# Two of the first weight chunks issued from ScalarE's queue, and VectorE casting each chunk's first columns

## The chip, the cores and the metric

The kernel runs on all eight cores of one Trainium2 chip. The 64 graphs of the batch are split by batch, eight graphs to a core; the cores don't talk to each other. The metric is device time in microseconds (us) of the slowest core. Before the change it is 123.13 us, the median of two runs (122.82 to 123.44).

## The reference, cut to what matters

Each graph has 128 tokens of 384 features and a 128 by 128 adjacency matrix. There are two layers (L = 2), then a residual and a layer norm without gain.

```
for l in range(L):
    m_left  = einsum('bsh,oh->bso', h, W_left[l])
    m_right = einsum('bsh,oh->bso', h, W_right[l])
    u_left  = einsum('bih,bjh->bij', h, m_left) / sqrt(384)
    u_right = einsum('bih,bjh->bij', h, m_right) / sqrt(384)
    u = u_left * (adj's upper triangle and diagonal) + u_right * adj's upper triangle, transposed
    e = exp(u) * adj
    attention = e / (sum(e, axis=2) + 1e-10)
    h = relu(layer_norm(attention @ (h @ W_lin[l].T + b_lin[l]), ln_a[l], ln_b[l]))
out = layernorm(x + h)
```

## The kernel before

A core's eight graphs are two groups of four, so that a group is 512 tokens (`TOK`). The features are kept on the partitions: x and the weights come in three chunks (`HC` = 3) of 128 features. Each float32 operand is split in two: a high part, which is the value cast to float32r, and a low part, which is the value less its high part. A product is three matmul passes: high by high, high by low, low by high. So nothing can be multiplied before the casts are done, and the third pass can't before the subtractions.

The program is written by hand, engine by engine. Each engine runs its list in order, and semaphores tie the lists together; there is no scheduler. The work at the start of the program is what the change touches:

- **SyncE's queue (SP)** issues all loads. The first six are the chunks of x for group 0 and of the left weights of layer 0, in turn: x 0, w 0, x 1, w 1, x 2, w 2 (lines 301 to 303). Then come the three chunks of the right weights (line 305), the linear weights, the bias and the rest. The left weights land in a buffer that the trace calls z (buffer 0), the right ones in z (buffer 1); x lands in x_in. An x chunk is 256 KB, a weight chunk 192 KB. Before line 315 SP waits until VectorE has made the low part of x 2.
- **VectorE (DVE)** makes the high parts of x (`first_x_high`, line 790), the low parts of x (`first_x_low`, line 794) and the low parts of the weights (`first_weights_low`, line 806). For chunk 0 alone it also casts the first 128 of the 384 weight columns (`first_columns_high`, line 799).
- **ScalarE (ACT)** loads its function table and then casts the weights' high parts (`first_weights_high`, line 576): columns 128 to 383 of chunk 0, and all 384 of the chunks after it.
- **TensorE (PE)** multiplies zeros six times (line 489) and then runs `project_first` (line 363): the left projection of group 0, the three chunks one after the other, in each of them three passes, and in each pass the three 128-column blocks of the output. These are 27 matmuls of 128x512. Behind them stands the right projection, `project` (lines 336 to 338), which writes c_bank, and then the rest of the program.

In `project_first` a chunk's first pass waits for the high part of x and of w, its second for the low part of x, its third for the low part of w. For chunks 1 and 2 the wait for w is for the whole cast by ACT.

Of the kernel before, what the change touches and what calls it, by code (L numbers as in the profile page):

```python
# [4 lines left out]
F32 = mybir.dt.float32  # L5
# [3 lines left out]
ACT = mybir.ActivationFunctionType  # L9
# [3 lines left out]
B, S, H, L = 64, 128, 384, 2  # L13
P = 128
G = 512 // S
NG = B // CORES // G
HC = H // P
# [13 lines left out]
LEFT, RIGHT, LIN = range(3)  # L31
# [5 lines left out]
DMA = 16  # L37
# [83 lines left out]
def build(nc, x_tok, x_feat, adj_pair, w_feat, b_lin, ln_feat, gain_in, offset_in, identity_in,  # L121
          triangles_in, out):
    ctx = ExitStack()
    with ctx:
        def sb(name, shape, dt=F32):
            return ctx.enter_context(nc.sbuf_tensor(name, shape, dt))
# [4 lines left out]
        def sem(name):  # L131
            return ctx.enter_context(nc.semaphore(name))
# [7 lines left out]
        gain = sb("gain", [P, H])  # L140
        offset = sb("offset", [P, H])
        half = sb("half", [P, 2])
        minus_half = sb("minus_half", [P, 2])

        w_hi = sb("w_hi", [P, L, KINDS, HC, H], F32R)
# [10 lines left out]
        m_lo = sb("m_lo", [P, HC, SIDES, TOK], F32R)  # L156
# [33 lines left out]
        def raw(buffer):  # L190
            flat = buffer[:].rearrange("p b h -> p (b h)")
            return flat[:, 0:HC * H].rearrange("p (c o) -> p c o", c=HC)

        raw_w = [[raw(z[0]), raw(z[1]), raw(hlin)], [raw(residual[0]), raw(residual[1]), raw(x_in[0])]]
# [5 lines left out]
        def place(key):  # L200
            return (tile + c_bank)[TILE_BANK[key]]
# [3 lines left out]
        w0_landed = [[sem(f"w0_landed{k}{c}") for c in range(HC)] for k in (LEFT, RIGHT)]  # L205
# [15 lines left out]
        w0_hi_done = sem("w0_hi_done")  # L221
# [20 lines left out]
        warm_zeros_set = sem("warm_zeros_set")  # L242
        x0_hi_done = sem("x0_hi_done")
        first_w_hi_done = sem("first_w_hi_done")
# [35 lines left out]
        def chunk(i):  # L280
            return slice(i * S, (i + 1) * S)
# [17 lines left out]
        @block.sync  # L299
        def _(sp):  # L300
            for c in range(HC):
                sp.dma_start(x_in[0][:, c], x_feat[0, :, c]).then_inc(x0_landed[c], DMA)
                sp.dma_start(raw_w[0][LEFT][:, c], w_feat[0, LEFT, :, c]).then_inc(w0_landed[LEFT][c], DMA)
            for c in range(HC):
                sp.dma_start(raw_w[0][RIGHT][:, c], w_feat[0, RIGHT, :, c]).then_inc(w0_landed[RIGHT][c], DMA)
            sp.dma_start(raw_w[0][LIN], w_feat[0, LIN]).then_inc(lin0_landed, DMA)
            sp.dma_start(bias[:], b_lin.partition_broadcast(P)).then_inc(bias_landed, DMA)
            sp.dma_start(triangles[:], triangles_in).then_inc(triangles_landed, DMA)
            sp.dma_start(adj[0][:], adj_pair[0]).then_inc(adj_landed[0], DMA)
            sp.dma_start(x_in[1][:], x_feat[1]).then_inc(x1_landed, DMA)  # L310
            sp.dma_start(adj[1][:], adj_pair[1]).then_inc(adj_landed[1], DMA)
            for k in (LEFT, RIGHT):
                sp.dma_start(raw_w[1][k], w_feat[1, k]).then_inc(w1_landed[k], DMA)
            sp.wait_ge(x0_lo_done, HC)
            sp.dma_start(raw_w[1][LIN], w_feat[1, LIN]).then_inc(w1_landed[LIN], DMA)
            sp.dma_start(identity[:], identity_in).then_inc(norm_consts_landed, DMA)
            sp.dma_start(ln_feature[:], ln_feat).then_inc(norm_consts_landed, DMA)
            sp.dma_start(gain[:], gain_in.partition_broadcast(P)).then_inc(norm_consts_landed, DMA)
            sp.dma_start(offset[:], offset_in.partition_broadcast(P)).then_inc(norm_consts_landed, DMA)
            sp.wait_ge(w1_lo_done, KINDS)  # L320
            for g in range(NG):
                sp.dma_start(residual[g][:], x_tok[g]).then_inc(residual_landed[g], DMA)

            for g, b in ((0, 0), (0, 2), (1, 0)):
                sp.wait_ge(result_done, g * G + b + 2)
                sp.dma_start(out[g, :, b:b + 2], residual[g][:, b:b + 2]).then_inc(stored, DMA)
            sp.wait_ge(result_done, LAYER1 - 1)
            sp.dma_start(out[1, :, 2], residual[1][:, 2]).then_inc(stored, DMA)
            sp.wait_ge(late_result_done, 1)
            sp.dma_start(out[1, :, 3], residual[1][:, 3]).then_inc(stored, DMA)  # L330
            sp.wait_ge(stored, DMA * 5)

        @block.tensor
        def _(pe):
# [9 lines left out]
            def project_first():  # L344

                for hc in range(HC):
                    x_high, x_low = ht_hi[0][:, hc, :], ht_lo[0][:, hc, :]
                    for part in range(3):
                        if part == 0:
                            pe.wait_ge(x0_hi_done, hc + 1)  # L350
                            if hc > 0:
                                pe.wait_ge(w0_hi_done, hc + 1)
                        elif part == 1:
                            pe.wait_ge(x0_lo_done, hc + 1)
                        else:
                            pe.wait_ge(w0_lo_done, hc + 1)
                        w = w_lo if part == 2 else w_hi
                        for t in range(HC):
                            if hc == 0 and part == 0 and t == 0:
                                pe.wait_ge(first_w_hi_done, 1)  # L360
                            if hc == 0 and part == 0 and t == 1:
                                pe.wait_ge(w0_hi_done, 1)
                            last = nc.tensor.matmul(place(("m", 0, t))[:], w[:, 0, LEFT, hc, chunk(t)],  # L363
                                                    x_low if part == 1 else x_high,
                                                    start=hc == 0 and part == 0,
                                                    stop=hc == HC - 1 and part == 2)
                            if hc == HC - 1 and part == 2:
                                last.then_inc(tile_full, 1)
# [119 lines left out]
            for _ in range(WARM_UP):  # L488
                nc.tensor.matmul(u_bank[0][:, 0], m_lo[:, 0, 0, 0:P], m_lo[:, 0, 0, 0:PAIR], start=True, stop=True)

            project_first()
            for t in range(HC, SIDES * HC):
                project(0, t)
# [77 lines left out]
        def _(act):  # L571
            def first_weights_high(kind, c):
                act.wait_ge(w0_landed[kind][c], DMA)

                columns = slice(P if (kind, c) == (LEFT, 0) else 0, H)
                nc.scalar.activation(w_hi[:, 0, kind, c, columns], raw_w[0][kind][:, c, columns], ACT.Copy)\
                  .then_inc(w0_hi_done, 1)

# [91 lines left out]
            def output(k):  # L670
# [3 lines left out]
                                     bias=out_shift[:, k:k + 1], scale=out_scale[:, k:k + 1])\  # L674
                  .then_inc(result_done, 1)

            first_weights_high(LEFT, 0)
            first_weights_high(LEFT, 1)
            first_weights_high(LEFT, 2)
            first_weights_high(RIGHT, 0)  # L680
            first_weights_high(RIGHT, 1)
# [105 lines left out]
        def _(dve):  # L787
            def first_x_high(c):
                dve.wait_ge(x0_landed[c], DMA)
                nc.vector.tensor_copy(ht_hi[0][:, c], x_in[0][:, c]).then_inc(x0_hi_done, 1)  # L790

            def first_x_low(c):
                dve.wait_ge(x0_hi_done, c + 1)
                nc.vector.tensor_tensor(ht_lo[0][:, c], x_in[0][:, c], ht_hi[0][:, c].bitcast(F32),
                                        ALU.subtract).then_inc(x0_lo_done, 1)

            def first_columns_high():
                dve.wait_ge(w0_landed[LEFT][0], DMA)
                nc.vector.tensor_copy(w_hi[:, 0, LEFT, 0, 0:P], raw_w[0][LEFT][:, 0, 0:P])\
                  .then_inc(first_w_hi_done, 1)  # L800

            def first_weights_low(kind, c):
                if (kind, c) == (LEFT, 0):
                    dve.wait_ge(first_w_hi_done, 1)
                dve.wait_ge(w0_hi_done, kind * HC + c + 1)
                nc.vector.tensor_tensor(w_lo[:, 0, kind, c], raw_w[0][kind][:, c],
                                        w_hi[:, 0, kind, c].bitcast(F32), ALU.subtract)\
                  .then_inc(w0_lo_done, 1)
# [219 lines left out]

            nc.vector.memset(m_lo[:, 0, 0, 0:PAIR].bitcast(F32), 0.0).then_inc(warm_zeros_set, 1)
            first_x_high(0)  # L1030
            first_columns_high()
            first_x_low(0)
            first_weights_low(LEFT, 0)
            first_x_high(1)
            first_x_low(1)
            first_weights_low(LEFT, 1)
            first_weights_low(LEFT, 2)
            first_x_high(2)
            first_x_low(2)
            first_weights_low(RIGHT, 0)  # L1040
            first_weights_low(RIGHT, 1)
            first_weights_low(RIGHT, 2)
# [259 lines left out]
```

## Time and profile before

| | us |
|---|---|
| median of two runs | 123.13 (122.82 to 123.44) |
| the profiled execution, its own time | 122.88 |
| its slowest core (6), span of the trace | 121.1 |
| spans of all cores | 120.0 to 121.1 |
| PE busy on core 6 | 109.0 (90%) |
| DVE busy | 88.3 (73%) |
| ACT busy | 63.9 (53%) |
| DMA engines of the core, share of the span | 30% |

The profile is that of core 6, the slowest. The span is from the first to the last instruction on that core; 1.8 us of the execution's time lie outside it. In the rows of the timeline, equal neighbouring instructions are merged: the first number is the start, the second how long the merged piece lasts, and xN is how many there are. The ends of matmuls are modelled and neighbours overlap, so PE's rate is read from one start to the next.

### The profile page before, as it was taken

To read this page: it belongs to the slowest core of one execution; us is meant where nothing else is said; L and a number is where in the kernel's file an instruction comes from. 1 tells how busy PE (TensorE), PEld (TensorE's weight loads), DVE (VectorE), ACT (ScalarE), POOL (GpSimd) and SP (SyncE) were. 2 spreads that over 40 slices of the span, in tenths; PEclk is the share of its full clock that TensorE was granted. 3 is DMA by queue.
4 is the path that set the end of the run, shared out by engine and by line. 5 is a ranking of instruction groups with operands and counts; after the bars stand their busy time and mean duration, and the time that the engine had idled before them with its cause. 6 is when DMAs were issued, how large, how long until landed. Compare 5 with 4: busy or idle time off the path is not lost.

```text
span 121.1 us, 1787 instructions; the slowest of 8 cores (120.0 to 121.1 us)
## 1 busy us (share of the span) xinstructions
PE 109.0 (90%) x638; PEld 100.4 (83%) x638; DVE 88.3 (73%) x229; ACT 63.9 (53%) x132; POOL 10.3 (9%) x25
## 2 busy tenths in 40 slices
PE   5399999999999999999999999999999999999100
PEld 4377888999888889999888889999999999997000
DVE  0556659728989789798878552469698879997971
ACT  4116455224673649485633376272853247699940
POOL 3000000000002110000001200000022000322330
PEclk9999999999999999999999999999999999999975
DMA  4999999978000000006910000000000000002143
GB/s 97 183 289 345 319 347 291 249 140 88 21 0 0 0 0 5 0 3 170 286 63 0 5 0 0 0 0 0 5 0 0 0 3 5 0 27 103 74 186 130
DMA packets 4184, 10.40 MB, mean 86 GB/s; under 512 B 592, under 2 KB 2128, under 8 KB 4176
## 3 DMA queue, kind: packets, MB, share of 16 engines
q1 hardware_dynamic: 4176, 10.29, 30.1%
q8 instruction: 5, 0.08, 0.3%
q14 instruction: 3, 0.02, 0.1%
HBM read 8.72 MB, written 1.57 MB: 85 GB/s over the span
## 4 chain that ended last, share of the span: by engine, by line
PE 88%; DVE 3%; DMA 3%; issue 1%; POOL 1%; POOLq 0%; ACT 0%; SPq 0%; DVEq 0%
PE tile L336 17%; PE tile L337 17%; PE tile L338 17%; PE tile L363 8%; PE u_bank L336 5%; PE u_bank L338 5%; PE u_bank L337 5%; DMA z<-w_feat_dram 3%; PE c_bank L473 2%; PE c_bank L467 2%; PE c_bank L470 2%; PE tile L484 2%; PE c_bank L337 2%; PE c_bank L338 2%; PE c_bank L336 2%
## 5 line engine op out<-in xcount | busy, mean ns | idle before, releaser
L337 PE MATMUL tile<-ht_lo,w_hi 128*128 128x512 f32 (+1 forms) x72 | 24.3, 337 | 0.0
L336 PE MATMUL tile<-ht_hi,w_hi 128*128 128x512 f32 (+1 forms) x72 | 24.2, 336 | 0.0
L338 PE MATMUL tile<-ht_hi,w_lo 128*128 128x512 f32 (+1 forms) x72 | 24.2, 336 | 0.0
L336 PE MATMUL tile<-w_hi,ht_hi 128*128 128x384 f32 x48 | 16.4, 342 | 0.0
L338 PE MATMUL tile<-w_hi,ht_lo 128*128 128x384 f32 x48 | 16.1, 335 | 0.0
L337 PE MATMUL tile<-w_lo,ht_hi 128*128 128x384 f32 x48 | 16.1, 335 | 0.0
L338 PEld LDWEIGHTS tile<-ht_hi,w_lo 128*128 128x128 f32 x72 | 13.6, 189 | 1.5
L336 PEld LDWEIGHTS tile<-ht_hi,w_hi 128*128 128x128 f32 x72 | 13.6, 189 | 1.2
L337 PEld LDWEIGHTS tile<-ht_lo,w_hi 128*128 128x128 f32 x72 | 13.6, 189 | 1.2
L336 PE MATMUL u_bank<-m_hi,ht_hi 128*128 128x256 f32 x48 | 13.8, 288 | 0.0
L607 ACT ACTIVATE m_hi<-tile 128x512 fp32r<-128x512 f32 x15 | 8.7, 595 | 9.5 <-PE tile L338 7.8
L338 PE MATMUL u_bank<-m_hi,ht_lo 128*128 128x256 f32 x48 | 13.6, 283 | 0.0
L337 PE MATMUL u_bank<-m_lo,ht_hi 128*128 128x256 f32 x48 | 13.6, 282 | 0.0
L869 DVE TENSOR_TENSOR m_lo<-tile,m_hi 128x512 fp32r<-128x512 f32 x15 | 10.0, 684 | 3.2 <-ACT m_hi L607 2.9
L625 ACT ACTIVATE hlin_hi<-hlin 128x384 fp32r<-128x384 f32 x14 | 7.2, 518 | 5.9 <-DVE hlin L888 5.9
L336 PEld LDWEIGHTS u_bank<-m_hi,ht_hi 128*128 128x128 f32 x48 | 9.1, 191 | 0.2 <-DVE m_lo L876 0.2
L338 PEld LDWEIGHTS u_bank<-m_hi,ht_lo 128*128 128x128 f32 x48 | 9.2, 191 | 0.0
L337 PEld LDWEIGHTS u_bank<-m_lo,ht_hi 128*128 128x128 f32 x48 | 9.2, 191 | 0.0
L914 DVE COPY_PREDICATED u_bank<-triangles,u_bank 128x256 f32<-128x256 uint32 (+1 forms) x9 | 3.6, 398 | 7.6 <-PE u_bank L338 7.5
L337 PEld LDWEIGHTS tile<-w_lo,ht_hi 128*128 128x128 f32 x48 | 9.0, 188 | 0.1
L336 PEld LDWEIGHTS tile<-w_hi,ht_hi 128*128 128x128 f32 x48 | 9.0, 188 | 0.1
L338 PEld LDWEIGHTS tile<-w_hi,ht_lo 128*128 128x128 f32 x48 | 9.0, 188 | 0.0
(101 smaller groups left out, 221.0 us busy)
## 6 DMA issues: line engine op xcount, KB each, us to landing
residual<-x_tok_dram SPq DMA_DIRECT2D x2, 768.0 KB, 6.3
z<-w_feat_dram SPq DMA_DIRECT2D x6, 192.0 KB, 6.7
residual<-w_feat_dram SPq DMA_DIRECT2D x2, 576.0 KB, 15.6
out_dram<-residual SPq DMA_DIRECT2D x3, 384.0 KB, 2.5
adj<-adj_pair_dram SPq DMA_DIRECT2D x2, 512.0 KB, 11.4
x_in<-x_feat_dram SPq DMA_DIRECT2D x3, 256.0 KB, 5.5
x_in<-x_feat_dram SPq DMA_DIRECT2D x1, 768.0 KB, 12.2
hlin<-w_feat_dram SPq DMA_DIRECT2D x1, 576.0 KB, 8.5
```

The lines of the kernel that those rows point to most:

```text
L336: nc.tensor.matmul(dst, lhs_hi, rhs_hi, start=first, stop=False)
L337: nc.tensor.matmul(dst, lhs_hi, rhs_lo, start=False, stop=False)
L338: return nc.tensor.matmul(dst, lhs_lo, rhs_hi, start=False, stop=last)
L363: last = nc.tensor.matmul(place(("m", 0, t))[:], w[:, 0, LEFT, hc, chunk(t)], x_low if part == 1 else x_high, start=hc == 0 and part == 0, ...
L467: nc.tensor.matmul(dst, att_hi[:, b], hlin_hi[:, b, :], start=True, stop=False)
L470: nc.tensor.matmul(dst, att_lo[:, b], hlin_hi[:, b, :], start=False, stop=False)
L473: nc.tensor.matmul(dst, att_hi[:, b], hlin_lo[:, b, :], start=False, stop=True)\
L484: last = nc.tensor.transpose(place(key)[:, chunk(b)], z[g][:, b, chunk(hc)], identity[:])
L607: nc.scalar.activation(m_hi[:, t % HC, t // HC, :], place(key)[:], ACT.Copy)\
L625: nc.scalar.activation(hlin_hi[:, b, 0:H], source, ACT.Copy).then_inc(hlin_hi_done, 1)
L869: nc.vector.tensor_tensor(m_lo[:, t % HC, t // HC, :], place(key)[:], m_hi[:, t % HC, t // HC, :].bitcast(F32), ALU.subtract)\
L914: nc.vector.copy_predicated(u[:, :, LEFT], triangles[:, RIGHT].bitcast(U32).unsqueeze(1).to_broadcast([P, k1 - k0, S]), u[:, :, RIGHT]).th ...
```

## The change

Chunks 1 and 2 of the left weights are no longer issued by SP. ScalarE issues them, after its table load and after a new activation of one column (`table_scratch`, input the zeros that DVE sets), which stands there so that the table load comes first. On DVE `first_columns_high` now runs for all three chunks, and ScalarE casts only columns 128 to 383 of each left chunk. PE waits for the first columns ahead of a chunk's first matmul and for ScalarE's part ahead of its second. On DVE, the high part of x 2, the first columns of w 2 and the low part of x 2 now stand ahead of the low part of w 2.

```diff
@@ SyncE
             for c in range(HC):
                 sp.dma_start(x_in[0][:, c], x_feat[0, :, c]).then_inc(x0_landed[c], DMA)
-                sp.dma_start(raw_w[0][LEFT][:, c], w_feat[0, LEFT, :, c]).then_inc(w0_landed[LEFT][c], DMA)
+
+                if c == 0:
+                    sp.dma_start(raw_w[0][LEFT][:, c], w_feat[0, LEFT, :, c]).then_inc(w0_landed[LEFT][c], DMA)
@@ TensorE, project_first
                         if part == 0:
                             pe.wait_ge(x0_hi_done, hc + 1)
-                            if hc > 0:
-                                pe.wait_ge(w0_hi_done, hc + 1)
...
-                            if hc == 0 and part == 0 and t == 0:
-                                pe.wait_ge(first_w_hi_done, 1)
-                            if hc == 0 and part == 0 and t == 1:
-                                pe.wait_ge(w0_hi_done, 1)
+                            if part == 0 and t == 0:
+                                pe.wait_ge(first_w_hi_done, hc + 1)
+                            if part == 0 and t == 1:
+                                pe.wait_ge(w0_hi_done, hc + 1)
@@ ScalarE
-                columns = slice(P if (kind, c) == (LEFT, 0) else 0, H)
+                columns = slice(P if kind == LEFT else 0, H)
...
+            act.wait_ge(warm_zeros_set, 1)
+            nc.scalar.activation(table_scratch[:], m_lo[:, 0, 0, 0:1].bitcast(F32), ACT.Copy)
+            for c in range(1, HC):
+                act.dma_start(raw_w[0][LEFT][:, c], w_feat[0, LEFT, :, c]).then_inc(w0_landed[LEFT][c], DMA)
             first_weights_high(LEFT, 0)
@@ VectorE
-            def first_columns_high():
-                dve.wait_ge(w0_landed[LEFT][0], DMA)
-                nc.vector.tensor_copy(w_hi[:, 0, LEFT, 0, 0:P], raw_w[0][LEFT][:, 0, 0:P])\
+            def first_columns_high(c):
+                dve.wait_ge(w0_landed[LEFT][c], DMA)
+                nc.vector.tensor_copy(w_hi[:, 0, LEFT, c, 0:P], raw_w[0][LEFT][:, c, 0:P])\
                   .then_inc(first_w_hi_done, 1)
...
             first_x_high(1)
+            first_columns_high(1)
             first_x_low(1)
             first_weights_low(LEFT, 1)
+            first_x_high(2)
+            first_columns_high(2)
+            first_x_low(2)
             first_weights_low(LEFT, 2)
-            first_x_high(2)
-            first_x_low(2)
```

The start of DVE's list before, from the zeros for TensorE's first multiplications to the low parts of the weights (x_in to ht is x, z to w is the weights):

```order
L1029 MEMSET m_lo 128x256
L790 CAST ht_hi<-x_in 128x512
L799 CAST w_hi<-z 128x128
L794 TENSOR_TENSOR ht_lo<-x_in,ht_hi 128x512
L806 TENSOR_TENSOR w_lo<-z,w_hi 128x384
L790 CAST ht_hi<-x_in 128x512
L794 TENSOR_TENSOR ht_lo<-x_in,ht_hi 128x512
L806 TENSOR_TENSOR w_lo<-z,w_hi 128x384 x2
L790 CAST ht_hi<-x_in 128x512
L794 TENSOR_TENSOR ht_lo<-x_in,ht_hi 128x512
L806 TENSOR_TENSOR w_lo<-z,w_hi 128x384 x3
```

The same stretch of DVE's list now:

```order
L1035 MEMSET m_lo 128x256
L796 CAST ht_hi<-x_in 128x512
L805 CAST w_hi<-z 128x128
L800 TENSOR_TENSOR ht_lo<-x_in,ht_hi 128x512
L812 TENSOR_TENSOR w_lo<-z,w_hi 128x384
L796 CAST ht_hi<-x_in 128x512
L805 CAST w_hi<-z 128x128
L800 TENSOR_TENSOR ht_lo<-x_in,ht_hi 128x512
L812 TENSOR_TENSOR w_lo<-z,w_hi 128x384
L796 CAST ht_hi<-x_in 128x512
L805 CAST w_hi<-z 128x128
L800 TENSOR_TENSOR ht_lo<-x_in,ht_hi 128x512
```

Two casts of 128 columns came in, one in each of chunks 1 and 2, ahead of the low part of x; and the low part of w 2, which stood ahead of all work on x 2, moved behind it.

The start of ScalarE's list before, from its table load to the first copies of the projection's results:

```order
L570 UNCONDITIONAL_BRANCH
L576 ACT_TABLE_LOAD
L576 ACTIVATE w_hi<-z 128x256
L576 ACTIVATE w_hi<-z 128x384 x5
L607 ACTIVATE m_hi<-tile 128x512 x3
```

And now:

```order
L571 UNCONDITIONAL_BRANCH
L680 ACT_TABLE_LOAD
L680 ACTIVATE table_scratch<-m_lo 128x1
L682 DMA z<-w_feat_dram 128x384 x2
L577 ACTIVATE w_hi<-z 128x256 x3
L577 ACTIVATE w_hi<-z 128x384 x3
L608 ACTIVATE m_hi<-tile 128x512 x3
```

The activation of one column and the two issues stand between the table load and the first cast, and the casts of chunks 1 and 2 of the left weights became 256 columns wide.

## Rows read from the trace of the kernel before

**Rows 1.** Span and mean granted TensorE clock, fastest and slowest core.

```profile
core 0: 120.0 us, clock 0.978
...
core 6: 121.1 us, clock 0.981
```

**Rows 2.** All waits of PE in core 6's whole span, from the list of waits.

```profile
PE tile L363 <- DVE w_hi L799: 2.1, 1, 2.1
PE u_bank L489 <- DVE m_lo L1029: 1.2, 1, 1.2
```

**Rows 3.** Timeline of PE, core 6: start, duration, engine, line, operation, count.

```profile
4.91 1.62 PE L363 MATMUL tile<-ht_hi,w_hi 128*128 128x512 f32 x3 [2.08 <-DVE w_hi L799]
...
8.89 1.49 PE L363 MATMUL tile<-ht_hi,w_hi 128*128 128x512 f32 x3
10.17 1.15 PE L363 MATMUL tile<-ht_lo,w_hi 128*128 128x512 f32 x3
11.16 0.86 PE L363 MATMUL tile<-ht_hi,w_lo 128*128 128x512 f32 x3
11.85 0.86 PE L363 MATMUL tile<-ht_hi,w_hi 128*128 128x512 f32 x3
...
14.14 0.39 PE L337 MATMUL c_bank<-ht_lo,w_hi 128*128 128x512 f32 x1
```

**Rows 4.** Timeline of PE, core 0, the fastest.

```profile
4.45 1.62 PE L363 MATMUL tile<-ht_hi,w_hi 128*128 128x512 f32 x3 [1.62 <-DVE w_hi L799]
...
8.43 1.08 PE L363 MATMUL tile<-ht_hi,w_hi 128*128 128x512 f32 x3
9.35 0.86 PE L363 MATMUL tile<-ht_lo,w_hi 128*128 128x512 f32 x3
...
13.02 0.39 PE L337 MATMUL c_bank<-ht_lo,w_hi 128*128 128x512 f32 x1
```

**Rows 5.** Timeline of DVE, core 6.

```profile
3.66 0.43 DVE L790 CAST ht_hi<-x_in 128x512 fp32r<-128x512 f32 x1 [2.54 <-DMA x_in<-x_feat_dram]
4.54 0.23 DVE L799 CAST w_hi<-z 128x128 fp32r<-128x128 f32 x1 [0.45 <-DMA z<-w_feat_dram]
...
7.21 0.43 DVE L790 CAST ht_hi<-x_in 128x512 fp32r<-128x512 f32 x1 [1.38 <-DMA x_in<-x_feat_dram]
...
8.31 0.56 DVE L806 TENSOR_TENSOR w_lo<-z,w_hi 128x384 fp32r<-128x384 f32 x1
...
11.16 0.69 DVE L794 TENSOR_TENSOR ht_lo<-x_in,ht_hi 128x512 fp32r<-128x512 f32 x1
```

**Rows 6.** Timeline of ACT, core 6.

```profile
0.73 1.28 ACT L576 ACT_TABLE_LOAD   x1 [0.73 <-PEq L1286]
4.54 0.42 ACT L576 ACTIVATE w_hi<-z 128x256 fp32r<-128x256 f32 x1 [2.53 <-DMA z<-w_feat_dram]
7.75 0.53 ACT L576 ACTIVATE w_hi<-z 128x384 fp32r<-128x384 f32 x1 [2.79 <-DMA z<-w_feat_dram]
9.67 0.53 ACT L576 ACTIVATE w_hi<-z 128x384 fp32r<-128x384 f32 x1 [1.39 <-DMA z<-w_feat_dram]
```

**Rows 7.** Timeline of SP's queue, core 6: issues of w 1, of w 2, and a later one.

```profile
2.11 0.43 SPq L303 DMA_DIRECT2D z<-w_feat_dram  x1
...
3.06 0.43 SPq L303 DMA_DIRECT2D z<-w_feat_dram  x1
...
4.96 0.74 SPq L306 DMA_DIRECT2D hlin<-w_feat_dram  x1
```

**Rows 8.** Core 6 from 1 to 2 us: busy times, PEclk, DMA share, GB/s.

```profile
1.00:2.00 1.00, 0.82 (x4) 0.82 (x5) 0.13 (x1) 1.00 (x1) 0.46 (x3) 1.00 0.30 49
```

**Rows 9.** Timeline of ACT, core 5: its cast of w 1.

```profile
8.02 0.52 ACT L576 ACTIVATE w_hi<-z 128x384 fp32r<-128x384 f32 x1 [3.52 <-DMA z<-w_feat_dram]
```

**Rows 10.** Timeline of PE, core 5: the first pass of chunk 1.

```profile
8.69 0.93 PE L363 MATMUL tile<-ht_hi,w_hi 128*128 128x512 f32 x3
```

**Rows 11.** Timeline of PE, core 3: the first pass of chunk 2.

```profile
11.12 0.96 PE L363 MATMUL tile<-ht_hi,w_hi 128*128 128x512 f32 x3 [0.23 <-DVE ht_hi L790]
```

More of the change, by code:

```diff
@@ L142, in build @@
         half = sb("half", [P, 2])
+        table_scratch = sb("table_scratch", [P, 1])
         minus_half = sb("minus_half", [P, 2])
@@ L795, in first_x_low @@
                                         ALU.subtract).then_inc(x0_lo_done, 1)
-            def first_columns_high():
-                dve.wait_ge(w0_landed[LEFT][0], DMA)
-                nc.vector.tensor_copy(w_hi[:, 0, LEFT, 0, 0:P], raw_w[0][LEFT][:, 0, 0:P])\
+            def first_columns_high(c):
+                dve.wait_ge(w0_landed[LEFT][c], DMA)
+                nc.vector.tensor_copy(w_hi[:, 0, LEFT, c, 0:P], raw_w[0][LEFT][:, c, 0:P])\
                   .then_inc(first_w_hi_done, 1)
             def first_weights_low(kind, c):
-                if (kind, c) == (LEFT, 0):
-                    dve.wait_ge(first_w_hi_done, 1)
+                if kind == LEFT:
+                    dve.wait_ge(first_w_hi_done, c + 1)
                 dve.wait_ge(w0_hi_done, kind * HC + c + 1)
@@ L1030, in _ @@
             first_x_high(0)
-            first_columns_high()
+            first_columns_high(0)
             first_x_low(0)
```

## The prediction

> **What bounds the kernel now.** I read the spans of the cores first, then PE's waits, then the timelines of the first 14 us engine by engine. The time is that of the slowest core, core 6 at 121.1 us, while core 0 takes 120.0 [rows 1]. On core 6 the whole list of PE's waits holds two entries: 1.2 us before the multiplications by zeros, and 2.1 us before the first real matmul, which waits for DVE's cast of the first 128 columns of w 0 [rows 2]. From there on PE runs without a gap that the list shows. So after 4.91 us an earlier load, or a faster cast, can bring nothing on this core unless it lets that first matmul start earlier or makes PE's rate higher.
>
> The two ends of the spread over the cores show how the start turns into the total. The same early matmul of the right projection starts at 14.14 on core 6 [rows 3] and at 13.02 on core 0 [rows 4]. To the end of the span it is 107.0 us on both (121.1 - 14.14 and 120.0 - 13.02). The total is therefore this start plus 107.0, and the whole difference of 1.1 us between the cores arises in `project_first`.
>
> There it has two parts. Core 0 starts 0.46 us earlier (4.45 against 4.91). And PE's rate changes on the way: on core 6 three matmuls take 1.28 us from start to start (8.89 to 10.17), later 0.69 us (11.16 to 11.85) [rows 3]. That is 0.427 and 0.23 us for 512 columns, the first PE's lower level of 1.2 GHz, the second near its upper one of 2.4 GHz. The column of the granted clock doesn't show it, it reads 1.00 already from 1 to 2 us [rows 8], so the durations decide. Each matmul at the low level costs 0.197 us more. On core 6 the first twelve are all slow, and the next three take 0.99 us (10.17 to 11.16), which is 1.5 slow ones: 13.5 slow, and the rise at about 10.8 us. On core 0 it is nine, and (0.92 - 0.69) / 0.197 = 1.2 of the next three [rows 4]: 10.2 slow, the rise at about 8.9. The difference, 3.3 x 0.197 = 0.65, and the 0.46 of the start make the 1.1. The slowest core is the one with a late start and a late rise. Ahead of either rise PE had worked without a gap from its first matmul on.
>
> **The change part by part.** The profiled execution took 122.88 us, 0.25 less than the median of 123.13; I sum against it and add 0.25.
>
> *The first matmul's start.* It needs x 0 (landed at 3.66), w 0 (landed at 4.54) and DVE's cast of 0.23 us [rows 5]. Both loads keep their place in SP's queue, ahead of everything, so nothing starts earlier; a gain is excluded here. A loss is not. ACT's table load ends at 2.01 us (0.73 + 1.28) [rows 6]. The one-column activation isn't in the trace of before; it costs between nothing and the 0.42 us of the 256-column cast [rows 6], and I take 0.2, since a cast of 128 columns takes DVE 0.23. Then w 1 is issued at about 2.2 to 2.4, against 2.11 before, and w 2 about 0.47 later, at about 2.8, against 3.06 [rows 7]. How long after an issue do bytes flow? The first issue is at 0.73, and from 1 to 2 us the DMA engines are busy for 0.30 of the time [rows 8], so it is about 1 us. From about 3.3 us on, w 1 can take engine time from w 0, which landed at 4.54. In one queue w 1 and two x chunks stood behind w 0; in two it may go beside it. The bounds: 0 if w 0's bytes are served first, and 0.88 us if all of w 1 went first, since w 0, of the same size, took 0.88 beyond x 0 (3.66 to 4.54) [rows 5]. I take 0.2, near the lower end, because a large part of the time up to 4.54 is over before w 1's bytes can come. A start later by d, with the rise where it was, costs only 0.23 / 0.427 = 0.54 d, because what is lost is slow time: 0.1 us. Both ends: 0 and 0.88 (the rise moving along).
>
> *Chunk 1.* PE needs it at 8.89 [rows 3]. Before, x 1 lands at 7.21, w 1 at 7.75, and ACT's cast of 0.53 ends at 8.28 [rows 5, 6], so 0.6 us are to spare. Now DVE casts the first columns in 0.23 instead: ready at 7.98 if w 1 lands where it did. That is 0.3 us more of a reserve that isn't used. If the queues share, x 1 lands last: in one queue 448 KB (x 1 and w 1) were there at 7.75; taken in turns, x 1 is complete after 512 KB, and x 2 with w 2, 448 KB, took from 7.75 to 9.67 [rows 6], so that is 7.75 + 64 x 1.92 / 448 = 8.02. With casts of 0.43 and 0.23 it is ready at 8.7. Still before 8.89. Cost 0 either way on the slowest core, hidden by the slow matmuls of chunk 0. If that cover is gone, as on a core with an early rise, each tenth late costs a tenth. Core 5 shows such a case: w 1 is cast from 8.02 to 8.54 [rows 9], and PE goes on at 8.69 [rows 10].
>
> *The low parts.* The low part of x 1 now follows the cast of w's columns: 7.98 + 0.69 = 8.67, needed at 10.17; that of w 1 at 9.23, needed at 11.16 [rows 3]. Cost 0.
>
> *Chunk 2.* Before, DVE made the low part of w 2 before it took x 2, and the low part of x 2 was done at 11.85 [rows 5], for a pass that starts at about 12.55 (11.85 + 0.69). Now the chain starts when w 2 is there (9.67) [rows 6]: columns to 9.9, low x to 10.6, low w to 11.15. The first pass needs it at 11.85. On core 6 no gain, since PE wasn't waiting. On core 3 it waited 0.23 us for the cast of x 2 [rows 11]; there it gains that, but core 3 isn't the slowest.
>
> *ACT and SP.* ACT's additions lie in its idle time of 2.53 us between table load and first cast [rows 6]: 0.2 + 2 x 0.47 = 1.1 us, and 1.7 if an issue takes the 0.74 of SP's longest one here [rows 7]; so done by 3.7 at the latest. Behind them waits the cast of w 0 at 4.54: cost 0; were the cover gone, PE's second matmul would wait. ACT's two narrower casts save 0.11 us each, where nobody waits. On SP two issues fall out, so x 2 goes out 0.47 us earlier and everything behind it 0.95 earlier, down to the wait at line 315. No one on PE waits for these [rows 2].
>
> *Sum:* 122.88 + 0.1 = 122.98, and with 0.25 for the median, **123.2 us**: no change that can be measured. What a measurement of this kernel can tell from no change is about 2%, here 2.5 us.
>
> **The rivals.**
> - *The queues are shared in earnest.* w 0 lands up to 0.88 us later, and the rise comes later too. Start and rise move together by 0.8: 123.13 + 0.8 = 123.9. For it: w 0 takes longer on core 6 than x 0 did, so the engines are already loaded. Against it: w 1 is issued 0.1 to 0.3 us later than before. The Trainium skill, "DMA: Bandwidth & Descriptors", section "Queues, rings and completion order", says that a DMA engine takes turns between the queues that have work, packet by packet, which is this rival's mechanism; no row here shows two loading queues.
> - *Slower by over 2%: chunk 1 comes too late.* From w 1 landing after 8.5 (8.89 less the 0.37 from landing to first matmul, 4.54 to 4.91), PE stops in the slow stretch. If the rise is put off beyond the block by that gap, the 13.5 matmuls that were fast cost 0.197 each: 2.7 us, 125.8. Below 8.5 nothing is lost. For it: w 1 needs 5.6 us from its issue already (2.11 to 7.75) [rows 6, 7]. Against it: the gap must come and take the rise with it, and sharing speeds w 1 up.
> - *Faster, a little.* x 1 and x 2 stand in front on SP's queue, DVE no longer holds x 2 back, and in an execution whose slowest core is one that waited like core 3 or 5, 0.2 to 0.5 us come back: 122.7. Against it: on core 6 PE never waited.
>
> **How the numbers follow.** Forecast 0.66, queues shared in earnest 0.16, a little faster 0.12, chunk 1 too late 0.06. The first three span 122.7 to 123.9; with the 0.3 us by which the two runs stand off their median, the range is 122.3 to 124.2, and it leaves the last rival out. Faster by over 2% would need an earlier first matmul, which nothing brings: 0.01. Slower by over 2%: 0.05, the last rival where it comes in full. Within 2%: 0.94.
>
> **What would show it.** The first matmul on the slowest core should start between 4.9 and 5.2 (as before plus 0 to 0.2), with w 0's landing telling the rivals apart: beyond 5.0 queues are shared in earnest. w 1 and x 1 should both be there by 8.1, with no wait of PE at 8.9. From the start of the second right matmul to the end it should be 107.0 again. DVE's cast of x 2 should come ahead of the low part of w 2, and the waits on cores like 3 and 5 shrink. I am wrong if PE's list of waits on the slowest core gets an entry in chunk 1 or 2, or if the first matmul starts before 4.4.

## The result and the profile after

The changed kernel takes 124.70 us (median, 124.28 to 125.11) against 123.13 before (122.82 to 124.12). The ratio is 1.0121, with a 95% interval of 1.0096 to 1.0145: slower by 1.2%, clear of noise, and outside the predicted range of 122.3 to 124.2. The profiled execution took 124.91 us, 2.03 more than the profiled one of before. One remark for all numbers below: in some executions the cores of one die show a lower granted clock and the time is several per cent longer; ratios leave these out, a median or a highest time may contain them.

Core 6 is again the slowest. The spans of the cores, from the first and the last instruction of each:

```profile
core 0: 122.6 us, clock 0.979
...
core 2: 120.6 us, clock 0.979
...
core 6: 123.1 us, clock 0.981
core 7: 120.6 us, clock 0.975
```

The list of PE's waits in core 6's whole span still has two entries, as in [rows 2]; the one before the first real matmul grew from 2.1 to 4.4 us:

```profile
PE tile L364 <- DVE w_hi L805: 4.4, 1, 4.4
PE u_bank L490 <- DVE m_lo L1035: 1.2, 1, 1.2
```

The timeline of PE on core 6, which answers to [rows 3]:

```profile
7.25 1.62 PE L364 MATMUL tile<-ht_hi,w_hi 128*128 128x512 f32 x3 [4.42 <-DVE w_hi L805]
...
11.23 1.48 PE L364 MATMUL tile<-ht_hi,w_hi 128*128 128x512 f32 x3
12.51 0.92 PE L364 MATMUL tile<-ht_lo,w_hi 128*128 128x512 f32 x3
13.26 0.86 PE L364 MATMUL tile<-ht_hi,w_lo 128*128 128x512 f32 x3
...
16.23 0.39 PE L340 MATMUL c_bank<-ht_lo,w_hi 128*128 128x512 f32 x1
```

From 16.23 to the end of the span it is 106.9 us, against 107.0 before. So all of the loss is ahead of it: 16.23 - 14.14 = 2.09 us. The first matmul starts 2.34 later (7.25 against 4.91), and 12.3 matmuls are slow instead of 13.5 (twelve, and (0.75 - 0.69) / 0.197 = 0.3 of the next three), which gives 1.2 x 0.197 = 0.24 back.

Why the first matmul is late stands in the timelines of DVE and of the queues on core 6, to be held against [rows 5, 6, 7]:

```profile
0.73 1.28 ACT L680 ACT_TABLE_LOAD   x1 [0.73 <-PEq L1294]
...
1.17 0.43 SPq L306 DMA_DIRECT2D z<-w_feat_dram  x1
1.17 0.86 ACTq L682 DMA_DIRECT2D z<-w_feat_dram  x2
...
2.02 0.20 ACT L680 ACTIVATE table_scratch<-m_lo 128x1 f32<-128x1 f32 x1
```

```profile
3.88 0.43 DVE L796 CAST ht_hi<-x_in 128x512 fp32r<-128x512 f32 x1 [2.75 <-DMA x_in<-x_feat_dram]
6.88 0.23 DVE L805 CAST w_hi<-z 128x128 fp32r<-128x128 f32 x1 [2.57 <-DMA z<-w_feat_dram]
```

x 0 landed about where it did (3.88 against 3.66), w 0 at 6.88 against 4.54. And ScalarE did not issue behind its table load: its two issues went out at 1.17 us, at the same moment as SP's issue of w 0, while the table load ran until 2.01 and the activation ahead of them in the program began at 2.02. What held them was only the semaphore that the activation waits for, set by DVE's memset at 1.12.

Over the eight cores w 0 came in two clusters: ready at 4.7, 4.9, 5.1 and 5.4 us on four, at 6.6 (twice), 6.75 and 6.9 on the others. Two cores of the first cluster end about where those of before did, at 120.6 (core 2, whose first matmul starts at 5.08, and core 7). The other two end at 121.6 and 121.7: core 1 has a late start for its cluster and a late rise, and on core 5 x 1 and w 1 come only at 9.6 to 9.7 and PE waits 0.82 us for them. The three slowest cores, at 122.6 to 123.1, are all of the second cluster, and since the slowest core makes the time, it does.

### The profile page after: what moved, and what is told of

The parts are those of the page before. It is cut to its first block, busy times and chain, and to the rows that moved or that the text cites. A ratio compares the mean times of both kernels' runs of the same rounds, so it can differ in the third digit from the quotient of the medians.

```text
span 123.1 us, 1792 instructions; the slowest of 8 cores (120.6 to 123.1 us)
## 1 busy us (share of the span) xinstructions
PE 108.9 (88%) x638; PEld 100.3 (81%) x638; DVE 88.4 (72%) x231; ACT 63.8 (52%) x133; POOL 10.3 (8%) x25
## 3 DMA queue, kind: packets, MB, share of 16 engines
HBM read 8.72 MB, written 1.57 MB: 84 GB/s over the span
## 4 chain that ended last, share of the span: by engine, by line
PE 86%; DMA 5%; DVE 3%; issue 1%; POOL 1%; POOLq 0%; ACT 0%; SPq 0%; DVEq 0%
PE tile L340 17%; PE tile L339 17%; PE tile L341 17%; PE tile L364 7%; PE u_bank L339 5%; PE u_bank L341 5%; PE u_bank L340 5%; DMA z<-w_feat_dram 5%; PE c_bank L474 2%; PE c_bank L468 2%; PE c_bank L471 2%; PE tile L485 2%; PE c_bank L341 2%; PE c_bank L339 2%; PE c_bank L340 2%
```

## The experiments

Sixteen kernels were run. All times are medians; "before" is the kernel before on the same chip.

**Which half of the change costs.** First the casts alone, with all loads on SP as before:

```diff
-                if c == 0:
-                    sp.dma_start(raw_w[0][LEFT][:, c], ...)
+                sp.dma_start(raw_w[0][LEFT][:, c], ...)
@@ ScalarE: without the one-column activation and its two issues
```

> All six first loads issued by SP in the old order; VectorE's and ScalarE's casts and TensorE's waits as in the change. Theory Q (the time was lost because w 1 and w 2, issued by ScalarE at 1.17 us and not at 2.3, take engine time from w 0): first matmul on the slowest core at 4.9 again, 123.1 us, at best 0.2 less. Rival C (the casts and the new order on VectorE cost the time): 124.5 or more. Rival T (a second queue costs by itself, whenever it is used): 123.1, as Q.

Measured: 123.46 us, ratio 0.9985 (0.9949 to 1.0022). Then the queue alone:

```diff
@@ the kernel before
+            act.wait_ge(warm_zeros_set, 1)
+            nc.scalar.activation(table_scratch[:], m_lo[:, 0, 0, 0:1].bitcast(F32), ACT.Copy)
+            for c in range(1, HC):
+                act.dma_start(raw_w[0][LEFT][:, c], ...)
@@ SyncE: only chunk 0 of the left weights
```

> Only the queue part: ScalarE issues w 1 and w 2 behind the one-column activation, casts and order on VectorE as before. Theory Q: w 0 lands between 4.7 and 6.9 us, 124.7 us. Rival C: 123.1. Rival T: 124.7.

Measured: 125.01 us, ratio 1.010 (1.0041 to 1.016), with w 0 at 4.6 to 4.7 us on three cores and at 5.4 to 7.4 on five. The queue is the whole loss; the casts and the new order on DVE show neither a cost nor a gain. Rival C falls.

The casts-only kernel also shows how far w 0 can vary with one queue: it was ready at 3.9 to 5.3 us over the cores, against 4.1 to 4.6 in the one profile of before. Its latest, core 5:

```profile
5.35 0.23 DVE L800 CAST w_hi<-z 128x128 fp32r<-128x128 f32 x1 [1.34 <-DMA z<-w_feat_dram]
```

**The issue time that the prediction had assumed.**

```diff
@@ the changed kernel
-            nc.scalar.activation(table_scratch[:], ..., ACT.Copy)
+            nc.scalar.activation(table_scratch[:], ..., ACT.Copy).then_inc(table_ready, 1)
+            act.wait_ge(table_ready, 1)
             for c in range(1, HC):
                 act.dma_start(raw_w[0][LEFT][:, c], ...)
```

> The changed kernel, but ScalarE waits for a semaphore that the one-column activation sets before it issues w 1 and w 2, so that they go out at about 2.3 and 2.8 us, where the prediction had put them. Theory Q: most of w 0 is through by then, w 0 lands by 5.2 at the latest, 123.2 to 123.7 us. Rival T: 124.7, w 0 as late as in the change. If w 0 lands as late as in the change, the prediction's 0.2 us for sharing was wrong even for its own issue time.

Measured: 125.06 us, ratio 1.0112 (1.0074 to 1.015). The issues went out at 2.25 us, and w 0 was on time on all eight cores (4.3 to 4.9). The part of my step on w 0 thus holds at its own issue time, its cost being nearly nothing. But the time is as bad, by another way. The timelines of core 5, the slowest, for ACT and then PE:

```profile
2.25 0.86 ACTq L685 DMA_DIRECT2D z<-w_feat_dram  x2
4.50 0.42 ACT L578 ACTIVATE w_hi<-z 128x256 fp32r<-128x256 f32 x1 [2.27 <-DMA z<-w_feat_dram]
9.59 0.42 ACT L578 ACTIVATE w_hi<-z 128x256 fp32r<-128x256 f32 x1 [4.68 <-DMA z<-w_feat_dram]
```

```profile
7.57 1.48 PE L365 MATMUL tile<-ht_hi,w_lo 128*128 128x512 f32 x3
9.97 1.62 PE L365 MATMUL tile<-ht_hi,w_hi 128*128 128x512 f32 x3 [0.92 <-DVE w_hi L808]
11.39 1.48 PE L365 MATMUL tile<-ht_lo,w_hi 128*128 128x512 f32 x3
12.66 1.48 PE L365 MATMUL tile<-ht_hi,w_lo 128*128 128x512 f32 x3
13.95 1.03 PE L365 MATMUL tile<-ht_hi,w_hi 128*128 128x512 f32 x3
```

w 1 landed at 9.0 to 9.7 us on the eight cores (7.3 to 8.0 before), PE stood before chunk 1, and on the three slowest cores, after waits of 0.78 to 0.92 us, it then ran at its lower level until 13.5 to 14.5 us. That is the prediction's slow rival in a smaller size. It isn't what every core did: on cores 1, 4, 6 and 7 the wait was 0.90 to 1.00, but the upper level had come already in the last pass of chunk 0, and it was still there behind the wait. Core 4:

```profile
7.54 1.14 PE L365 MATMUL tile<-ht_hi,w_lo 128*128 128x512 f32 x3
9.57 0.95 PE L365 MATMUL tile<-ht_hi,w_hi 128*128 128x512 f32 x3 [0.90 <-DVE w_hi L808]
```

**Why w 1 is late there.** To the held kernel this adds one wait:

```diff
@@ SyncE
+            sp.wait_ge(w0_landed[LEFT][1], DMA)
             for c in range(HC):
                 sp.dma_start(raw_w[0][RIGHT][:, c], ...)
```

> The kernel with the held issue, and besides SP waits for w 1 before it issues the right weights, so that only x 1 and x 2 stand beside w 1 and w 2. In the held kernel w 1 landed at 9.2 to 9.7 us and TensorE waited for it. Theory S (the engines take turns, so SP's later transfers go ahead of w 1): w 1 lands by 8.3, no wait in chunk 1, 123.4 us. Rival U (a transfer from ScalarE's queue is late for another reason, for instance a slow start of that queue): w 1 at 9.2 or later, 125 us.

Measured: w 1 at 8.0 to 8.8 us, about 0.9 earlier than in the held kernel. The transfers that SP issues later do delay it, as theory S has it, but they are not all of it: by 8.3 it was there on two cores only, and what holds it besides stays open. The time is no answer here, 126.6 us (1.0255, 1.0211 to 1.0299), since now the right weights and the linear weights behind them are late; on core 3, the slowest, PE waits for both (`c_bank` and L822):

```profile
PE tile L341 <- DVE w_lo L822: 2.8, 1, 2.8
PE tile L366 <- DVE w_hi L809: 1.8, 1, 1.8
PE u_bank L492 <- DVE m_lo L1039: 1.2, 1, 1.2
PE c_bank L341 <- DVE w_lo L816: 0.5, 1, 0.5
```

**What a gap in the slow stretch costs, with one queue.** Casts as in the change, but SP issues x 0, w 0, x 1, x 2, w 1, w 2:

```diff
@@ SyncE
+            for c in range(1, HC):
+                sp.dma_start(raw_w[0][LEFT][:, c], ...)
             for c in range(HC):
                 sp.dma_start(raw_w[0][RIGHT][:, c], ...)
```

> Casts and waits as in the change, but one queue: SP issues x 0, w 0, x 1, x 2, w 1, w 2. w 1 stands behind x 2 and should land at about 8.5 to 9 us, w 0 at 4.1 to 4.6 as before. Theory G (a gap of TensorE in the slow stretch puts the clock's rise off, and that is what the held kernel paid): gaps of 0.3 to 0.8 us, the rise on some cores after 12 us, 124 to 124.8 us. Rival H (a gap costs only itself, halved, as the slow time is lost): 123.4 us.

Measured: 124.71 us, ratio 1.012 (1.0086 to 1.0153). A late chunk 1 costs as much without a second queue. The cores differ by their gap. Core 0, then core 4, the slowest:

```profile
9.16 1.58 PE L366 MATMUL tile<-ht_hi,w_hi 128*128 128x512 f32 x3 [0.20 <-DVE w_hi L803]
10.58 0.87 PE L366 MATMUL tile<-ht_lo,w_hi 128*128 128x512 f32 x3
...
9.50 1.62 PE L366 MATMUL tile<-ht_hi,w_hi 128*128 128x512 f32 x3 [0.81 <-DVE w_hi L803]
10.92 1.48 PE L366 MATMUL tile<-ht_lo,w_hi 128*128 128x512 f32 x3
12.20 1.48 PE L366 MATMUL tile<-ht_hi,w_lo 128*128 128x512 f32 x3
13.48 1.14 PE L366 MATMUL tile<-ht_hi,w_hi 128*128 128x512 f32 x3
```

After a wait of 0.20 us the upper level is there from 10.58 on; after 0.81 it comes only past 13.5, and on cores 3 and 7 of this run (0.60 and 0.82) only past 13. But core 1, with the longest wait of all, has the upper level right behind it:

```profile
9.93 0.94 PE L366 MATMUL tile<-ht_hi,w_hi 128*128 128x512 f32 x3 [0.88 <-DVE w_hi L803]
10.70 0.85 PE L366 MATMUL tile<-ht_lo,w_hi 128*128 128x512 f32 x3
```

Counted over all kernels: on the cores where PE has no wait, or only one of up to 0.5 us, behind its first real matmul, about 14 matmuls at most run at the lower level. The six cores with 17 to 20 matmuls at the lower level (2, 3 and 5 of the held kernel, 3, 4 and 7 of this one) all had a wait of 0.60 to 0.92 us in chunk 1 ahead of the rise. Two more with such a wait (core 1 here, core 5 of the changed kernel with 0.82) had the upper level at once. So a gap ahead of the rise can cost far more than itself, and the slowest core is one where it does: rival H falls, and theory G holds for six of eight cores. Why it didn't on the other two stays open; the length of the wait doesn't tell them apart.

**What on the second queue delays w 0.** Only w 2 goes there, w 1 is back on SP:

```diff
@@ the changed kernel
-            for c in range(1, HC):
+            for c in range(2, HC):
                 act.dma_start(raw_w[0][LEFT][:, c], ...)
@@ SyncE: c < 2 in place of c == 0
```

> The changed kernel, but w 1 is back on SP and only w 2 is issued by ScalarE (at 1.17 us, beside w 0): half of the bytes on the second queue. Theory Q (bytes beside w 0 delay it): w 0 lands half as late as in the change, 4.5 to 5.7 us, 123.8 to 124.3 us. Rival T (a second queue in use costs by itself): w 0 as late as in the change, up to 6.9, 124.7 us.

Measured: 124.70 us, ratio 1.0118 (1.0094 to 1.0143). Half the bytes cost the same. w 0 is ready at 4.6 to 4.9 on four cores and at 6.2 to 6.9 on four: the same two clusters, here core 6, then core 7:

```profile
4.57 0.23 DVE L805 CAST w_hi<-z 128x128 fp32r<-128x128 f32 x1 [0.46 <-DMA z<-w_feat_dram]
...
6.93 0.23 DVE L805 CAST w_hi<-z 128x128 fp32r<-128x128 f32 x1 [2.47 <-DMA z<-w_feat_dram]
```

Next, the same with SP's first two issues swapped:

```diff
@@ SyncE, chunk 0
-    sp.dma_start(x_in[0][:, 0], ...); sp.dma_start(raw_w[0][LEFT][:, 0], ...)
+    sp.dma_start(raw_w[0][LEFT][:, 0], ...); sp.dma_start(x_in[0][:, 0], ...)
```

> Only w 2 is issued by ScalarE, at 1.17 us, but SP issues w 0 first (0.73) and x 0 second (1.17), so that x 0 shares its moment with w 2. Theory I: w 0 lands by 4.1, x 0 between 4.6 and 6.9. Rival B, or any rule on w 0's own buffer or place: w 0 late as well. Time about 124.7 us by either, because x 0 and w 0 are both needed first.

Measured: 125.07 us, ratio 1.0163 (1.0116 to 1.0211). Core 6, ACT's cast of w 0 and DVE's of x 0:

```profile
3.51 0.42 ACT L578 ACTIVATE w_hi<-z 128x256 fp32r<-128x256 f32 x1 [1.28 <-DMA z<-w_feat_dram]
```

```profile
6.15 0.43 DVE L797 CAST ht_hi<-x_in 128x512 fp32r<-128x512 f32 x1 [5.02 <-DMA x_in<-x_feat_dram]
```

Now w 0 is there by 3.3 to 3.6 on every core, and x 0 comes at 4.6 to 6.9. It is not w 0 that suffers but whatever stands second on SP when ScalarE issues at 1.17. What SP issued 0.44 us ahead isn't touched. Two runs moved the issue in time, both with w 2 alone. Half a microsecond later, behind a second memset of DVE:

```diff
-            act.wait_ge(warm_zeros_set, 1)
-            nc.scalar.activation(table_scratch[:], ..., ACT.Copy)
+            act.wait_ge(late_zeros_set, 1)      # set by a 128x384 memset of VectorE
             for c in range(2, HC):
```

> As the kernel in which only w 2 is issued by ScalarE, but the issue waits for a second memset of VectorE and goes out at about 1.7 us, half a microsecond after SP has issued w 0 and beside SP's issue of x 1. Theory I (what delays w 0 is an issue at the same moment on both queues, 1.17 us): w 0 lands at 4.1 to 4.9 on every core, x 1 is late instead, up to 9 us, 123.2 to 124.5 us. Rival B (what is in flight on a second queue delays w 0): w 0 still beyond 5.5 us on some cores, 124.5 us. The table load moves behind the issue and ends by 3.5 us, ahead of w 0.

Measured: the issue went out at 1.57, w 0 was ready at 3.9 to 4.9 on all cores, and x 1 came at 6.8 to 9.2 (6.4 to 7.2 before). On core 3 that made a gap of 1.93 us, three matmuls at the upper level behind it and then the lower level until after 13 us: 124.81 us, ratio 1.0133 (1.0093 to 1.0173), above what I had expected. And at once, without wait or activation:

```diff
-            act.wait_ge(warm_zeros_set, 1)
-            nc.scalar.activation(table_scratch[:], ..., ACT.Copy)
             for c in range(2, HC):
```

> Only w 2 is issued by ScalarE, at once, at 0.73 us, beside SP's issue of x 0 and 0.44 us ahead of w 0. Theory I: x 0 is the late one (beyond 5 us on some cores), w 0 lands after it or close to it. Rival B: x 0 hardly moves since w 2 is half through by then, w 0 is late as in the change. Both give 124 to 125 us; what lands late tells them apart.

Measured: 125.05 us, ratio 1.014 (1.0093 to 1.0187). Issued at 0.73, w 2 makes both late: x 0 at 4.1 to 5.1, w 0 at 4.8 to 7.2. Theory I is the nearer one, with x 0 beyond 5 us on four cores and w 0 behind it, but w 0 came as late as rival B had it. Together: a transfer on the second queue delays what SP issues at its moment and later.

In the last of this group w 0 itself changed queue:

```diff
@@ the kernel before
+            act.dma_start(raw_w[0][LEFT][:, 0], ...)   # ScalarE, at once
@@ SyncE: c > 0 only
```

> The kernel before, but w 0 alone is issued by ScalarE, at once (0.73 us), and all else by SP in the old order. Two queues are in use from the start, but only one transfer stands beside w 0 at a time: first x 0, then x 1. Theory Q: w 0 starts 0.44 us earlier and shares with x 0, both land at about 4.0 to 4.6, 122.8 to 123.3 us. Rival T: w 0 at 5 us or later, 124 us or more.

Measured: 124.23 us, ratio 1.0041 (1.0007 to 1.0076). Issued 0.44 us earlier, w 0 was there by 4.3 to 4.8 on five cores but at 5.5 to 6.1 on three. An earlier issue on the other queue was no earlier landing. The likely reason, not tried by itself, is that the x chunks now go beside it; x 0 was late too, at 4.1 to 5.0.

**Bytes or mere use.** Casts only, and ScalarE issues a transfer at 1.17 us that nobody needs early:

```diff
+            act.wait_ge(warm_zeros_set, 1)
+            nc.scalar.activation(table_scratch[:], ..., ACT.Copy)
+            act.dma_start(ln_feature[:], ln_feat).then_inc(norm_consts_landed, DMA)
```

> The casts-only kernel (all first loads on SP); ScalarE issues, behind the one-column activation, only the layer norm's constants of 3 KB (24 bytes a partition), at 1.17 us beside SP's issue of w 0. Theory N (the use of the second queue at that moment delays w 0, whatever its size): w 0 beyond 5.5 us on some cores, 124.7 us. Rival M (the bytes and packets beside it matter): w 0 at 4.1 to 5.1 us, 123.1 to 123.4 us.

> The same with the identity matrix, 64 KB (512 bytes a partition), a third of w 2. Theory N: 124.7 us as with w 2. Rival M: a third of the delay of w 2's 192 KB, w 0 up to 5.3 us, 123.4 to 123.7 us. If 3 KB does nothing and 64 KB costs as much as 192 KB, a number of packets or their share decides and not the bytes.

Measured: 122.96 us with 3 KB (0.9986, 0.9955 to 1.0017) and 123.05 with the 64 KB of the identity matrix (0.9999, 0.9962 to 1.0036). Mere use of the queue shows no cost; theory N falls. But the bytes don't count in proportion either. One row by kernel, from the casts of all eight cores, shows a step; KB is what SP had issued up to that transfer plus what ScalarE had put beside it (for w 2 alone 192):

| transfer | KB | ready at, us |
|---|---|---|
| w 0, before | 448 | 4.1 to 4.6 |
| w 0, casts only | 448 | 3.9 to 5.1 on seven cores, 5.3 on one |
| w 0, 64 KB beside it | 512 | 4.3 to 5.0 on seven cores, 5.7 on one |
| w 0, w 2 beside it | 640 | 4.6 to 4.9 on four, 6.2 to 6.9 on four |
| w 0, the change | 832 | 4.7 to 5.4 on four, 6.6 to 6.9 on four |
| x 1, before | 704 | 6.4 to 7.2 |

Between 5.4 and 6.2 little lands: 7 of the 288 landings of x 0 and w 0 that the eight cores of all 18 kernels show, with 19 still later. With one queue and the old order, w 0 was never later than 5.4. The windows of core 6 before the change show a dip there (last two columns: busy share of the DMA engines and GB/s):

```profile
2.50:3.50 1.00, 0.33 (x2) 0.03 (x1) 0.00 (x0) 0.00 (x0) 0.00 (x0) 1.00 1.05 289
...
4.50:5.50 1.00, 0.59 (x2) 0.53 (x3) 0.96 (x3) 0.42 (x1) 0.00 (x0) 1.00 0.60 130
...
6.50:7.50 1.00, 1.00 (x4) 0.81 (x3) 0.29 (x1) 0.00 (x0) 0.00 (x0) 1.00 1.00 324
```

The mean over the eight cores is 338, 232, 118, 209 and 263 GB/s for the five windows from 2.5 to 7.5 us; with w 2 on ScalarE it is 307, 309, 103, 244 and 251. In every other kernel too the window from 4.5 to 5.5 is the lowest of the five, at 74 to 173, but for the one with w 2 issued at once (213, next to the lowest). The engines don't stand still in it: before the change they are busy for 0.56 to 0.90 of it, and move a third of what they move from 2.5 to 3.5. Before the change x 0 and w 0 are just through when the dip comes, on every core. With 192 KB more beside it, w 0 is pushed into the dip on half of the cores and lands behind it. This reading joins all rows of the table, but no run moved the dip or took it away, so it is argued and not shown; what makes the dip wasn't tried and stays open.

**Can the clock's rise be had earlier?** Since the slowest core before is one with a late rise, the zeros were lengthened: 12 on the kernel before, then 12, 15 and 18 with the casts.

```diff
-WARM_UP = 6
+WARM_UP = 12
```

> The kernel before with 12 multiplications by zeros instead of 6, so that TensorE works from 1.2 us to about 4.2 and hardly stands before its first real matmul. If the rise of the clock depends on work without a gap ahead of it (theory G), it comes 1 to 3 us earlier, 5 to 10 matmuls fewer are slow, and 122 us or less results. If zeros don't count or the rise has another cause: 123.1. If they run into the first matmul: up to 0.2 more.

> The casts-only kernel with 12 multiplications by zeros. With 12 zeros alone TensorE's fast cores waited for chunk 1 (8.1 to 9.0 us) and for the cast of x 2 (up to 11.9 us). The new order on VectorE takes x 2 at about 9. If these waits set the slowest core: 122.3 to 122.7 us, 0.4% to 0.9% under the kernel before. If the slowest core is still one with a late rise: 122.9 to 123.2.

> The casts-only kernel with 15 multiplications by zeros, ending at about 4.75 us (12 end at 4.11). With 12, cores whose gap before the first real matmul was 0.2 to 0.4 us had the fast level by 5.5 to 6 us, those with 0.7 to 0.8 only after 8.5. Theory G (the gap puts the rise off): with gaps under 0.3 nearly all cores are fast by 7 us, the slowest core is then set by chunk 1's landing (8 to 9 us) and chunk 2's (10 us), 122.0 to 122.5 us. If the rise has nothing to do with the gap: slowest core as before, 122.9 to 123.3.

> The same with 18, ending at about 5.4 us: no gap on nearly any core, but the first real matmul starts up to 0.8 us later. Since landings then bound the fast cores, the late start costs nothing there: 122.0 to 122.5 us by theory G, 123.3 to 123.6 if the gap doesn't matter.

Measured: ratios 0.9976 (0.9949 to 1.0003), 0.9986 (0.9959 to 1.0013), 0.9983 (0.9943 to 1.0023) and 0.9962 (0.9907 to 1.0016): none is shown to be faster. That more zeros bring the rise forward is shown, though: with 18 no core waits between the zeros and the first matmul, and all eight are fast by 8 us, where the rise came at 8.4 to 10.8 before. What a wait there does is mixed. With 12 zeros alone, cores 0 and 6, which waited 0.23 and 0.36 us, were fast by 5.7; cores 1 and 5, with 0.73 and 0.81, only past 8.5; but cores 7 and 2, with 0.83 and 1.39, were fast from their first matmul on. Core 5, then core 7:

```profile
4.92 1.62 PE L363 MATMUL tile<-ht_hi,w_hi 128*128 128x512 f32 x3 [0.81 <-DVE w_hi L799]
...
4.94 0.93 PE L363 MATMUL tile<-ht_hi,w_hi 128*128 128x512 f32 x3 [0.83 <-DVE w_hi L799]
```

Core 3 of the run with 18:

```profile
5.19 1.48 PE L363 MATMUL tile<-ht_hi,w_hi 128*128 128x512 f32 x3
6.47 0.96 PE L363 MATMUL tile<-ht_lo,w_hi 128*128 128x512 f32 x3
7.27 0.84 PE L363 MATMUL tile<-ht_hi,w_lo 128*128 128x512 f32 x3
8.95 0.92 PE L363 MATMUL tile<-ht_hi,w_hi 128*128 128x512 f32 x3 [0.84 <-DVE w_hi L800]
```

PE is through chunk 0 early and then waits 0.84 us for w 1, which lands at 8.6. Where 18 zeros bring the second right matmul to 12.7 to 13.5 us over the cores, it was 13.0 to 14.1 before: the slow matmuls were covering the loads, and without them the landing of chunk 1 is the bound (five of the eight cores wait for it, 0.41 to 1.19 us). Two executions took 122.2 and 122.3 us, below any of before, but over all of them the interval contains 1.

## Why the prediction was wrong

*What bounds the kernel* held: the total is the start of the early right matmul plus 107 us on nearly every core of both kernels (106.8 to 107.3 after), and the difference between cores is made of the first start and the number of slow matmuls.

*The first matmul's start* is the step that failed, in three places. It put ScalarE's issues behind the table load, at 2.2 to 2.4 us; they went out at 1.17. It gave sharing 0.2 us, with 0.88 as the upper bound; the start moved by 2.34, and the prediction's own sign for queues shared in earnest, w 0 beyond 5.0, came. The bound assumed that 192 KB beside w 0 can cost no more than 192 KB took; it left out that the engines' rate isn't even in time, which the gap between w 0 (4.54) and x 1 (7.21) in the rows of before could have told. And it took the rise as fixed (0.54 of the delay): it moved from 10.8 to 12.6, and the delay cost 2.09 of 2.34, or 0.89.

The issue time wasn't the only error. With it as assumed, the time was 125.06, because the step on *chunk 1* fails there. It had x 1 as the last to land, at 8.02, and w 1 earlier; w 1 landed at 9.0 to 9.7. In that step I gave the second queue its turn against x 1 and x 2 only, and not against all that SP issues behind them; holding these back gave 0.9 of the 1.7 us, and the rest stays open.

*The low parts, chunk 2, ACT and SP*: the casts alone give 0.9985 (0.9949 to 1.0022), so the casts' cost of nothing holds. DVE's casts of x 2 came ahead of the low part of w 2 as foreseen, and nobody on the slowest core gained.

*The rivals.* The shared queues were the right mechanism for the change itself, with a price of 0.8 us where 1.6 was measured (124.70 less 123.13) and a chance of 0.16. So the direction was seen and the price was half of the true one. The Trainium skill, "DMA: Bandwidth & Descriptors", section "Queues, rings and completion order", says that the engines take turns between queues. The runs agree with it so far as one transfer of 192 KB on the second queue (w 0 up to 6.9 us) did what two did (up to 6.9); they don't show the turns themselves. The slow rival, a gap that takes the rise along, is what the held kernel and the late chunk 1 on one queue showed, at 1.1% and 1.2% and not the 2% it was priced at, since not every matmul behind the gap stayed slow. The Trainium skill, same page, section "Issuing engines are not separate DMA queues", says that a second issuing engine saves only the time of the issue. SP's later transfers did go out earlier here (the right weights at 2.58 us, not 3.53), no core gained by it, and the time rose by 1.2%.

## What to carry to other kernels

Two transfers that the first instruction needs are best left alone at the head: here a load of 192 KB, needed 4 us later or more, cost over 1% when it was issued beside them on another queue, while 64 KB showed no cost. Before pricing a delay by bytes, look at when transfers land: where little lands for a while, a small push can cost that whole while. And a gap of TensorE before its clock has risen should be priced with the rise, not alone, since on some core it may take the rise along; a rise won earlier is worth only what the loads allow.

## What the runs showed that was not expected

An issue of a DMA on ScalarE's queue doesn't wait for the table load or the activation that stand ahead of it in the program: it went out at 1.17 us, the activation began at 2.02. Only a semaphore set by the activation held it (2.25).

A transfer of 192 KB on ScalarE's queue at 1.17 us cost 1.5 us of the total; one of 64 KB at the same moment showed no cost.

The same wait of TensorE ahead of the rise, 0.82 us, put the rise off past 13 us on core 7 of the kernel with one queue, and had fast matmuls right behind it on core 5 of the changed kernel.
